# Writing out all loops of a two-layer network, and loading the constants of its later stages during the first attention

### What is the reference?

```python
def reference(...):
    x = L0_attn_x                                  # 4 x 1024 x 128
    xn = layernorm(x)
    s = attn(xn)                                   # 16 heads of 8, rotary, full softmax
    for l in range(2):                             # the gate branch
        xn = _layer(xn, wqkv[l], q_scale[l], k_scale[l], wo[l], ln_g[l], ln_b[l], w1[l], b1[l], w2[l], b2[l])
    x = x + s * silu(xn)
    xn = layernorm(x)
    s = latent_attn(xn)                            # 8 heads of 32, keys and values from a latent of 64
    g = experts(xn)                                # top-1 of 8, capacity 512
    return x + s * silu(g)

def _layer(x, wqkv, qs, ksc, wo, lg, lb, w1, b1, w2, b2):
    q, k, v = split(shift_token(x) @ wqkv)         # 8 heads of 64
    q, k = rotary_xpos(l2norm(q) * qs, l2norm(k) * ksc)
    x = x + local_attention(q, k, v) @ wo          # windows of 64, looking one back
    h = layernorm(shift_token(x)) * lg + lb
    a, g = split(h @ w1 + b1)
    return x + (a * gelu(g)) @ w2 + b2
```

### What does the change do?

All remaining hardware loops become Python loops, so that each iteration stands in the program with constant wait values. A new class takes memory for the constants of the windowed attentions, feed-forwards, middle and final stages and the small tables of the experts. SyncE issues their loads in the first attention, behind the first rows of maxima and ahead of unit 1's operands, and waits for them at the end of that attention. GpSimd prepares tables and masks in eight pieces, one behind the negations of each of the first eight turns. The second attention, the enter stage, `chunk_turns` and `turns` have their `Fori` replaced by `for`; the loads and waits in the later stages are taken out.

```diff
     M = P // heads
@@ -235,6 +235,8 @@
             both(0)
             for v in range(UNITS - 1):
                 both(v + 1)
+                pool.wait_ge(s_parts, 2 * v + 4)
+                constants.prepare(pool, v)
 
         @block.sync
         def _(sp):
@@ -267,6 +269,7 @@
             load(sp, 0, 0, 0)
             load_values(0, 0)
             rows(0, 0, 1)
+            constants.load(sp)
             sp.wait_ge(s_cleared_later, 1)
             unit(0, 0, first=True)
             for i in range(UNITS // 2 - 1):
@@ -274,6 +277,7 @@
                 unit(2 * i + 2, 0)
             unit(UNITS - 1, 1, last=True)
             sp.wait_ge(s_rows[1][1], 16 * ROWS * (UNITS // 2))
+            constants.loaded(sp)
 
         @block.tensor
         def _(pe):
@@ -604,7 +608,7 @@
 
             negate(0, 0, HT)
             negate(1, 1, job_base(0) + id_of("max", 2 * HT - 1, first=True) + 1)
-            with pool.Fori(0, UNITS - 1) as v:
+            for v in range(UNITS - 1):
                 negate(2 * v + 2, 0, job_base(v) + id_of("next", HT - 1) + 1)
                 negate(2 * v + 3, 1, job_base(v + 1) + id_of("max", 2 * HT - 1) + 1)
             beside(pool)
...
-            sp.dma_start(wq, wqkv[bass.ds(layer, 1), :, :].rearrange("a p (w n) -> (a p) w n", w=3)).then_inc(s["w"], 16)
-            sp.dma_start(wo_sb, wo[bass.ds(layer, 1), :, :].rearrange("a (c p) n -> (a p) c n", p=P)).then_inc(s["w"], 16)
-            sp.dma_start(scales, q_scales[bass.ds(layer, 1), :, :, :, :].rearrange("a p x w d -> (a p) x w d"))\
-                .then_inc(s["w"], 16)
-            sp.dma_start(tabs, tables).then_inc(s["w"], 16)
-            sp.dma_start(mask_f, masks).then_inc(s["w"], 16)
...
-            pe.wait_ge(s["w"], WEIGHTS)
             pe.wait_ge(s["clear"], CLEARED)
-            pe.wait_ge(s["tab"], 5)
             turns(pe, turn)
...
-            dve.wait_ge(s["w"], WEIGHTS)
-            nc.vector.tensor_scalar(scales[:, :, 0, :], scales[:, :, 0, :], 8.0, None, ALU.mult).then_inc(s["tab"], 1)
-            dve.wait_ge(s["tab"], 1)
-            for x in range(2):
-                nc.vector.tensor_tensor(tabs[:, x], tabs[:, x],
-                                        scales[:, x].unsqueeze(1).broadcast_to([P, TB, 2, DH]), ALU.mult)\
-                    .then_inc(s["tab"], 1)
-            for w in range(2):
-                rows = slice(DH * w, DH * (w + 1))
-                nc.vector.tensor_copy(mask[rows], mask_f[rows, :, DH * w:DH * w + P].unsqueeze(2).broadcast_to(
-                    [DH, 2, PAIRS, P])).then_inc(s["tab"], 1)
-            dve.wait_ge(s["tab"], 5)
             turns(dve, turn)
     arena.at = mark
...
-            act.dma_start(w1_sb, w1[bass.ds(layer, 1), :, :].rearrange("a p (w n) -> (a p) w n", w=2)).then_inc(s["w"], 16)
-            for k in range(BLOCKS):
-                act.dma_start(w2_sb[0:size[k], k, :], w2[bass.ds(layer, 1), HB * k:HB * k + size[k], :].rearrange(
-                    "a r n -> (a r) n")).then_inc(s["w"], 16)
-            act.dma_start(b1_sb[0:HB], b1[bass.ds(layer, 1), :, :, :].rearrange("a r w k -> (a r) w k")).then_inc(s["w"], 16)
-            act.dma_start(b2_sb, b2[bass.ds(layer, 1), :, :].rearrange("a p n -> (a p) n")).then_inc(s["w"], 16)
-            act.dma_start(ln_sb, ln[bass.ds(layer, 1), :, :].rearrange("a p n -> (a p) n")).then_inc(s["w"], 16)
-            act.wait_ge(s["w"], 16 * LOADS)
...
+class Constants:
+
+
+    def __init__(self, nc, sem, arena, t):
+        self.nc, self.t = nc, t
+        self.wo1 = arena.f32(2, D)
+        self.iota8, self.token, self.first_k, self.ones = arena.f32(8), arena.f32(TILES), arena.f32(P), arena.f32(P)
+        self.mark = arena.at
+        self.size = [HB, HB, HID - 2 * HB]
+        self.wqkv, self.wo = arena.f32(2, 3, INNER), arena.f32(2, HEADS // 2, D)
+        self.scales, self.eights = arena.f32(2, 2, 2, DH), arena.f32(2, DH)
+        self.raw = arena.f32(2, TB, 2, DH)
+        self.tables = [arena.f32(2, TB, 2, DH) for _ in range(2)]
+        self.mask_f = arena.f32(2, 2 * SPAN)
+        self.mask = arena.bf16(2, HEADS // 2, P)
+        self.w1, self.w2 = arena.f32(2, 2, HID), arena.f32(2, BLOCKS, D)
+        self.b1, self.b2, self.ln = arena.f32(2, 2, BLOCKS), arena.f32(2, D), arena.f32(2, 2)
+        self.w_out, self.b_out = arena.f32(D), arena.f32(D)
+        self.wq, self.wkd = arena.f32(2, D), arena.f32(64)
+        self.wku, self.wvu = arena.f32(2, D), arena.f32(2 * D)
+        self.wsw, self.bsw = arena.f32(8), arena.f32(8)
+        self.s_tables, self.s_weights, self.s_ready = sem("k_tables"), sem("k_weights"), sem("k_ready")
+
+    def load(self, sp):
+
+        t = self.t
+        for dst, src in ((self.raw, t["xpos"]), (self.mask_f, t["masks"]),
+                         (self.scales, t["qk_scales"].rearrange("l p x w d -> p l x w d"))):
+            sp.dma_start(dst, src).then_inc(self.s_tables, 16)
+        for dst, src in ((self.wqkv, t["wqkv"].rearrange("l p (w n) -> p l w n", w=3)),
+                         (self.wo, t["wo"].rearrange("l (c p) n -> p l c n", p=P)),
+                         (self.w1, t["w1"].rearrange("l p (w n) -> p l w n", w=2)),
+                         *((self.w2[0:self.size[k], :, k, :], t["w2"][:, HB * k:HB * k + self.size[k], :].rearrange("l r n -> r l n"))
+                           for k in range(BLOCKS)),
+                         (self.b1[0:HB], t["b1"].rearrange("l r w k -> r l w k")),
+                         (self.b2, t["b2"].rearrange("l p n -> p l n")),
+                         (self.ln, t["ln_gb"].rearrange("l p n -> p l n")),
+                         (self.w_out, t["w_out"]), (self.b_out, t["b_out"]),
+                         (self.wq, t["l1_wq"].rearrange("p (c n) -> p c n", c=2)), (self.wkd, t["l1_wkd"]),
+                         (self.wku[0:64], t["l1_wku"].rearrange("p (c n) -> p c n", c=2)), (self.wvu[0:64], t["l1_wvu"]),
+                         (self.wsw, t["l1_wsw"]), (self.bsw, t["l1_bsw"]),
+                         (self.wo1, t["l1_wo"].rearrange("(c p) n -> p c n", p=P)), (self.iota8, t["iota8"]),
+                         (self.token, t["token"]), (self.first_k, t["first_k"]), (self.ones, t["ones"])):
+            sp.dma_start(dst, src).then_inc(self.s_weights, 16)
+
+    def loaded(self, sp):
+
+        sp.wait_ge(self.s_weights, 16 * 22)
+
+    def prepare(self, pool, turn):
+
+        if turn == 0:
+            self.clear(pool)
+        elif turn == 1:
+            self.scale(pool)
+        elif turn < 6:
+            self.rotary(pool, *divmod(turn - 2, 2))
+        elif turn < 8:
+            self.masks(pool, turn - 6)
+
+    def clear(self, pool):
+
+        self.nc.gpsimd.memset(self.wku[64:P], 0.0).then_inc(self.s_ready, 1)
+        pool.wait_ge(self.s_ready, 1)
+        self.nc.gpsimd.memset(self.wvu[64:P], 0.0).then_inc(self.s_ready, 1)
+        pool.wait_ge(self.s_ready, 2)
+        self.nc.gpsimd.memset(self.eights, 8.0).then_inc(self.s_ready, 1)
+        pool.wait_ge(self.s_ready, 3)
+
+    def scale(self, pool):
+
+        pool.wait_ge(self.s_tables, 48)
+        self.nc.gpsimd.tensor_tensor(self.scales[:, :, :, 0, :], self.scales[:, :, :, 0, :],
+                                     self.eights.unsqueeze(1).broadcast_to([P, 2, 2, DH]), ALU.mult).then_inc(self.s_ready, 1)
+        pool.wait_ge(self.s_ready, 4)
+
+    def rotary(self, pool, layer, x):
+
+        self.nc.gpsimd.tensor_tensor(self.tables[layer][:, x], self.raw[:, x],
+                                     self.scales[:, layer, x].unsqueeze(1).broadcast_to([P, TB, 2, DH]), ALU.mult)\
+            .then_inc(self.s_ready, 1)
+        pool.wait_ge(self.s_ready, 5 + 2 * layer + x)
+
+    def masks(self, pool, w):
+
+        rows = slice(DH * w, DH * (w + 1))
+        self.nc.gpsimd.tensor_copy(self.mask[rows], self.mask_f[rows, :, DH * w:DH * w + P].unsqueeze(2).broadcast_to(
+            [DH, 2, HEADS // 2, P])).then_inc(self.s_ready, 1)
+        pool.wait_ge(self.s_ready, 9 + w)
...
-            for piece, value in ((vrow, 0.0), (vrow[:, :, :, 32:33], 1.0), (wku_sb, 0.0), (wvu_sb, 0.0), (lat, 0.0)):
+            for piece, value in ((lat, 0.0), (vrow, 0.0), (vrow[:, :, :, 32:33], 1.0)):
...
-            pe.wait_ge(s["w"], 16 * LOADS)
-            pe.wait_ge(s["clear"], 5)
             chunk_turns(pe, ((1, turn_stream), (2, turn_attention), (1, queries), (2, project_attention), (1, router),
                              (1, keys_values)))
 
         @block.scalar
         def _(act):
-            for dst, src in ((w_out_sb, w_out), (b_out_sb, b_out), (wq_sb, wq.rearrange("p (c n) -> p c n", c=2)),
-                             (wkd_sb, wkd), (wsw_sb, wsw), (bsw_sb, bsw)):
-                act.dma_start(dst, src).then_inc(s["w"], 16)
-            act.wait_ge(s["clear"], 5)
-            act.dma_start(wku_sb[0:LR], wku.rearrange("p (c n) -> p c n", c=2)).then_inc(s["w"], 16)
-            act.dma_start(wvu_sb[0:LR], wvu).then_inc(s["w"], 16)
```

(116 more changed lines are left out.)

### Where does the old version spend its time?

The page is one execution under the profiler, slowest core; times in us unless marked ns, Lnnn a source line. Parts: engine busy times, 40 slices in busy tenths (PEclk is TensorE's granted clock), DMA queues, the critical chain, the costliest instruction groups (busy, mean ns, idle before and its releaser), DMA issues. The chain is left out here.

```text
span 2640.5 us, 55722 instructions
## 1 busy us (share of the span) xinstructions
PE 2250.8 (85%) x19316; PEld 1014.2 (38%) x19316; DVE 1631.1 (62%) x2384; ACT 1468.2 (56%) x2940; POOL 727.8 (28%) x878
## 2 busy tenths in 40 slices
PE   4489999999995999965999968660879999999995
PEld 2212222222223767633676645430532222222224
DVE  5589999999955777544776735432035555555542
ACT  2249999999993776621667632440314444444442
POOL 2200000000005788512878812104000101101025
PEclk8769999999997999987999989785869999999997
DMA  4611101101102222122222222682421111011113
GB/s 138 178 34 42 42 22 42 42 22 42 42 2 73 51 53 54 38 78 73 55 54 52 51 50 75 168 216 95 125 62 44 30 48 48 24 48 48 31 30 85
DMA packets 202898, 165.28 MB, mean 63 GB/s; under 512 B 55610, under 2 KB 173300, under 8 KB 202484
## 3 DMA queue, kind: packets, MB, share of 16 engines
q1 hardware_dynamic: 193944, 153.34, 21.9%
q10 hardware_dynamic: 6748, 5.69, 0.8%
q0 software_dynamic: 2048, 4.20, 0.7%
HBM read 90.92 MB, written 54.53 MB: 55 GB/s over the span
## 5 line engine op out<-in xcount | busy, mean ns | idle before, releaser
L433 DVE TENSOR_REDUCE arena<-banks 128x1 f32<-128x1024 f32 x512 | 589.1, 1214 | 30.0 <-PE banks L286 29.1
L382 ACT ACTIVATE arena<-banks 128x512 f32<-128x512 f32 x1024 | 552.2, 598 | 36.3 <-PE banks L309 26.8
L778 DVE TENSOR_REDUCE arena<-banks 128x1 f32<-128x1024 f32 x256 | 312.9, 1224 | 285.5 <-PE banks L640 285.5
L755 ACT ACTIVATE arena<-banks 128x512 f32<-128x512 f32 x512 | 277.9, 595 | 356.7 <-PE banks L676 356.7
L286 PE MATMUL banks<-arena 48*128 48x512 bf16 x1024 | 323.3, 395 | 33.8 <-DMA arena<-qk 29.0
L321 PE MATMUL banks<-arena 128*32 128x256 f32 x4096 | 327.6, 392 | 13.3 <-ACT arena L398 13.3
L309 PE MATMUL banks<-arena 51*128 51x512 bf16 x1024 | 316.7, 384 | 2.0 <-DMA arena<-arena 1.9
L640 PE MATMUL banks<-arena 32*128 32x512 f32 x1024 | 298.0, 672 | 13.5 <-DMA arena<-qk 11.6
L669 PE MATMUL banks<-arena 32*128 32x512 f32 x1024 | 301.5, 649 | 0.0
L686 PE MATMUL banks<-arena 128*64 128x512 f32 x1024 | 277.5, 621 | 0.0
L1265 POOL TENSOR_TENSOR arena<-arena 128x16 f32<-128x16 f32 x64 | 186.4, 2912 | 68.3 <-DVE arena L1469 67.3
(11 more groups left out here) (219 smaller groups left out, 3518.5 us busy)
## 6 DMA issues: line engine op xcount, KB each, us to landing
arena<-arena SPq DMA_DIRECT2D x128, 132.0 KB, 2.3
v<-arena SPq DMA_DIRECT2D x64, 256.0 KB, 3.3
arena<-v SPq DMA_DIRECT2D x32, 512.0 KB
arena<-qk SPq DMA_DIRECT2D x62, 256.0 KB
qk<-arena SPq DMA_DIRECT2D x64, 128.0 KB, 2.3
stream<-arena SPq DMA_DIRECT2D x24, 256.0 KB, 2.3
arena<-qk SPq DMA_DIRECT2D x62, 96.0 KB
arena<-in_L_attn_x SPq DMA_DIRECT2D x16, 256.0 KB, 3.6
```

What stands on the lines that cost most here:

```text
L382: nc.scalar.activation(probs[:, which % RING, :], stbank(e), ACT.Exp, scale=scale).then_inc(s_exp, 1)
L433: nc.vector.tensor_reduce(rowmax[half][:, at:at + 1], wide(k), AX.X, ALU.max).then_inc(s_jobdone, 1)
L755: nc.scalar.activation(probs[:, n % RING, :], stbank(n), ACT.Exp, scale=scale).then_inc(s_exp, 1)
L778: nc.vector.tensor_reduce(rowmax[half][:, h, t:t + 1], wide(n), AX.X, ALU.max).then_inc(s_jobdone, 1)
```

### How long did it take before?

| what | value |
|---|---|
| median of 3 runs | 2640.19 us (2636.55 to 2644.02) |
| the profiled execution's own time | 2642.32 us |
| span of its trace | 2640.5 us |
| TensorE busy | 2250.8 us (85%) |
| VectorE busy | 1631.1 us (62%) |
| ScalarE busy | 1468.2 us (56%) |
| GpSimd busy | 727.8 us (28%) |
| first attention, 137 to 820 us | TensorE 638.38, VectorE 608.27, ScalarE 589.60, GpSimd 43.83 us busy |
| second attention, 1900 to 2500 us | TensorE 584.85 of 600 us busy |
| start of a windowed attention, 1225 to 1235 us | TensorE 0.00 us busy, DMA 259 GB/s |

### What did the forecast say?

The prediction placed the change in waits where stages begin: gains of 39 us less one 12 us stop in the first attention make 27 us, so 2613 us, range 2590 to 2630.

### What happened to the run time?

New time over old: 0.9899, so faster.

The changed kernel takes 2614.52 us (median of 4, 2610.0 to 2618.46) against 2641.89 us for the kernel before beside it: a ratio of 0.9899, with a 95% interval of 0.9876 to 0.9922, that is 27.4 us less. The profiled spans are 2611.9 and 2640.5 us, 28.6 us apart.

A forecast was written before the change was run, and what follows sets the result against it.

The forecast's parts named there:

- the feed-forwards: At each feed-forward's start, the norm no longer waits for seven weight loads beside the stream: 2.5 us each, 5 us gained.
- the loops: Written-out loops take away branches and computed wait values, mostly off TensorE's path: 3 us gained.
- the stop: Early in the first attention, 5.7 MB of constants queue ahead of the next unit's Q and K: TensorE stops about 12 us, once.
- Windowed attention: At each windowed attention's start, with tables and weights resident, TensorE starts earlier: 11 us for each of two layers, 22 us.
- Middle stage: The middle stage's 13.0 us wait ends on a weight load issued after GpSimd's clearing: 5 us gained.
- the block of small constants ahead of the experts: The block that loads four small constants goes, with its barrier: 4 us gained.
- GpSimd's table and mask pieces: In the first attention, pieces of about 2.4 us, one per unit, run where GpSimd is idle: cost nothing.
- the strongest rival: Small-packet constants hold the first unit for 50 us while GpSimd's pieces slow VectorE's reductions: about 2655 us; chance of slower 0.04.

### Why was the prediction right, and where its steps missed?

The prediction was 2613 us as gains of 39 us at stage starts and in loops, less one stop of 12 us in the first attention. The time was 2614.52 us. Earlier stage starts on one side and one stop on the other were there as forecast. That the number came out so close is luck: three terms were far too small and cancelled (the feed-forwards 5 us for 14.2, the loops 3 for about 10 to 12, the stop 12 for 23.1), and the stop had another cause.

The main cause of the measured 27.4 us: later stages no longer wait for their own constants. Against the kernel with the loops alone written out, TensorE's wait at the start of the windowed attentions fell from 16.3 and 17.9 us to 5.2 and 6.7, of the feed-forwards from 18.0 and 17.8 to 10.8 and 10.9, of the middle stage from 13.6 to 8.2 and of the experts from 14.6 to 10.4. That is 46.2 us. The loops written out gave 9.8 us in the spans. The stop took back 23.1 us. 46.2 and 9.8 less 23.1 are 32.9; the spans differ by 28.6, and the 4.3 us between are spread over the entry stage (1.6 longer than with the loops alone), the way from the experts to the second attention (1.3) and others. That remainder wasn't traced. With the same 25 loads spread over eleven units of the first attention, so that the stop is gone, the kernel took 2589.77 us, 54.4 less than before.

Windowed attention, 11 us each, because tables and weights no longer have to be loaded there: nearly right. TensorE's wait fell by 12.3 and 13.4 us (17.58 to 5.24 and 20.05 to 6.67), of which 1.2 and 2.1 us are what writing out the loops gave at the same places.

Feed-forward, 2.5 us each: too small by a factor near 3. TensorE's wait fell from 17.9 to 10.8 us at the first and from 17.9 to 10.9 at the second, 14.2 us together. I took the weights to arrive beside the stage's input. They didn't: before, the norm began 10.03 us behind the stage's first load and was released by the last of seven loads, which was issued 6 us into the stage, as the issue of a small bias load ahead of it took 3.08 us; after, it began 3.06 us behind and was released by its input. The row of TensorE's waits named only VectorE and hid the load that VectorE waited for; that load should have been looked up.

Middle stage and the block of small constants ahead of the experts, 5 and 4 us: TensorE's waits at these starts fell by 4.8 (12.96 to 8.17) and 3.7 us (14.01 to 10.35). Right.

Loops written out, 3 us: four times too small. The kernel before with its loops alone written out was about 12 us faster (2631.81 against 2644.13 us). I looked at TensorE's share in the steady second attention, which indeed didn't change (672.9 and 672.5 us). What can be named of the gain lies at stage starts that are a chain of short steps: in the second windowed attention SyncE came to the stream's first issue 0.92 us sooner behind its first load, and a table load of 1283 ns had stood in the first step of each windowed attention. The rest of the 12 us wasn't traced. The Trainium skill, "ScalarE: Activation LUTs", section "What ACT_TABLE_LOAD costs", has the same 1283 ns; the trace agrees. The Trainium skill, "Runtime: NRT & Kernel Launch", section "Instruction fetch mechanics", says that a taken branch to a page that isn't resident makes the engine wait for its fetch, while straight code is fetched ahead. The traces show more fetching and less time: packets of the first instruction queue went from 93 to 155 with the loops alone written out, and to 154 in the kernel after. How much of the 12 us is fetch, no run here shows.

The stop, 12 us: this step failed in size and in cause. I let Q and K wait for 5.7 MB to be transferred in 22 to 28 us, and arrive at 189. The transfer was faster, 411 GB/s from 170 to 175, and the large loads were through by 180. What lasted was SyncE's issuing of the 25 loads, from 165.44 to 192.34. Then came what I had left out, the 13 issues of the next unit's own Q, K and V and the landing of V, so that TensorE stopped from 180.2 to 200.99. That 26.9 us of issues lie near the 22 to 28 us of my transfer is chance. That the issues are long only back to back is shown by the same 25 issues at 12.0 us when spread, against 26.0. Two more runs moved a part of the loads behind later units: with the four small-packet loads moved, 0.35 of 5.7 MB, the stop was 11.6 us, with the five largest moved it was 9.6, and with all of them spread there was none. The stop also costs clock: TensorE restarts at the 1.2 GHz level (0.50 from 200 to 205, where the kernel before had 1.00), and the 20.7 us of wait are 23.1 us in the length of the stage. The 50 us of the strongest rival didn't come.

GpSimd's table and mask pieces in the first attention, nothing: right. They are 13 us in all, each up to 2.36 us, and VectorE's 512 reductions for the maxima averaged 1218 ns against 1214 before. With the loads spread, the first attention and the wait behind it took 661.9 us; the kernel before without its 12.3 us of longer wait would be 661.0. So loads and pieces together cost about 1 us there, no more than single executions differ by.

### What carries over to other kernels?

Constants that later stages need can be loaded while an earlier stage computes, but not ahead of that stage's own next operands on the same engine's queue: issue them behind, a few per unit, here worth another 25 us. Price a row of loads by the time of its issues when the queue is full, not by its bytes alone, and look for the one whose DMA share is low while it moves. And when a row says that a stage's start waits for VectorE, look one step further for the load that VectorE waited for.

### What did the runs show of the hardware that was not expected?

- An issue on SyncE is held up by the loads ahead of it. The load of w1, a feed-forward weight of 682 KB, took SyncE 0.44 us alone and 4.82 us behind five other loads of 3.8 MB; b1, a bias of 5.3 KB in runs of 24 bytes, took 0.46 us alone, and with b2 behind it 6.16 us after the pieces of the other feed-forward weight, w2. Most free-standing issues took 0.42 to 0.60 us each.
- A load can move on about one of the 16 DMA engines: the third piece of w2, 113 rows a layer and 113 KB, went at 22 GB/s and a DMA share of 0.07 with nothing beside it, while the two pieces of 114 rows a layer reached 129 GB/s at 0.43. The share of one engine is an estimate from 0.07 times 16.
- A hardware loop around a stage changes where ScalarE's table is loaded: one load of 1283 ns per turn at the top of the body, where in straight code the two windowed attentions had one between them, at 1255.86, 23 us behind its stage's start at 1232.49.
- Loads from HBM ran at 411 GB/s over 5 us beside a working TensorE, with one core in use. The Trainium skill, "DMA: Bandwidth & Descriptors", section "Where 436 GB/s comes from", names 435 GB/s as the ceiling of the memory ports and about 358 as what HBM allows a core; the measured rate lies under the first and above the second, so the 358 was no limit here, with one core in use.
